# A recommendation tower's interaction layer rebuilt around pieces of 32 samples, with sums in 64 columns

### What is the reference?

```python
# 512 samples, 26 sparse features, tables of 64 columns; E = 128, PROJ = 32
e = stack([tbl_f[ids[:, f]] for f in range(26)], axis=1)        # 512 x 26 x 64
x = layer_norm(dense_t @ Wd.T, gd, bd)                          # 512 x 128
y = layer_norm(einsum('bnd,ed->bne', e, Ws), gs, bs)            # norm over 128
y = einsum('bne,pn->bep', y, Wsi)                               # 26 features -> 32
y = layer_norm(y, gsi, bsi)                                     # norm over 32
T = concatenate([x[:, None, :], swapaxes(y, 1, 2)], axis=1)     # 512 x 33 x 128
Z = einsum('bnd,bmd->bnm', T, T)                                # 33 x 33 interactions
out = layer_norm(Z[:, TRIL_I, TRIL_J] @ Wl.T, gl, bl)           # 528 pairs -> 512, 384 used
h = concatenate([out[:, :384], dense], axis=1)                  # 512 x 640
h = relu(h @ W_top1 + b_top1); h = relu(h @ W_top2 + b_top2)
return h @ W_top3
```

### Which lines change?

The sum over the features and the embedding change places. The rows are scaled first, by a deviation taken from a product with the centred weight's Gram matrix (64 columns a chunk), then summed over the features (`mix`, 64 columns stationary, two halves of 16 samples on two halves of the partitions), and only the sums are embedded (`embed`). Their bias is added by VectorE as it reads PSUM (`biased`). All 104 row chunks have their own buffers. The work is cut into 16 pieces of 32 samples, and the stages of a piece are spread over following steps. The interactions take two samples per product, 64 columns stationary and 67 moving; every pair is kept once (`low_columns`, `fold`), so that the linear stage has four products and a fifth (`linear`). TensorE products with slices of the identity move the interactions between partitions (`relay`) in place of VectorE copies and DMAs. There is no loop any more. The diff, cut to its core:

```diff
             pool.wait_ge(idx_ready, 1)
-            for k in range(NBLK):
-                for c in range(NC):
-                    if k and c % 2 == 0:
-                        pool.wait_ge(r_done, NPAIR * (k - 1) + c // 2 + 1)
+            for i in range(NPIECE):
+                for n, c in enumerate(piece_chunks(i)):
+                    g = chunk(i, c)
                     pool.indirect_dma_start(
-                        out=rows[:, c // 2, (c % 2) * D:(c % 2 + 1) * D], out_offset=None, in_=tables,
-                        in_offset=bass.IndirectOffsetOnAxis(ap=idx[:, NC * k + c:NC * k + c + 1], axis=0),
-                    ).then_inc(gathered[c // 2], 16)
+                        out=rows[:, g, :], out_offset=None, in_=tables,
+                        in_offset=bass.IndirectOffsetOnAxis(ap=idx[:, g:g + 1], axis=0),
...
+            def turn(i):
+                if i >= 1:
+                    pe.wait_ge(r_sb, i)
+                cs = piece_chunks(i)
+                for j in range(len(gathered[i])):
+                    pe.wait_ge(gathered[i][j], 16 * len(cs[2 * j:2 * j + 2]))
+                    c = min(chunk(i, cs[0]) + 2 * j, chunk(i, cs[-1]) - 1)
+                    got = nc.tensor.transpose(pR[:, P * j:P * (j + 1)], rows[:, c:c + 2, :], ident)
+                got.then_inc(r_done, 1)
+            def weigh(i):
+                pe.wait_ge(r_sb, i + 1)
+                if i >= 1:
+                    pe.wait_ge(v_mul, i)
+                n = len(piece_chunks(i))
+                for j in range(len(gathered[i])):
+                    w = D * min(2, n - 2 * j)
+                    got = mm(pV[:, P * j:P * j + w], rowsT[:, i % 2, P * j:P * (j + 1)], gram[:, P - w:P],
+                             start=True, stop=True)
+                got.then_inc(v_done, 1)
+            def mix(i):
+                pe.wait_ge(r_scaled, i + 1)
+                if i >= 1:
+                    pe.wait_ge(u_sb, i)
+                both = [list(bank_parts(2 * (i % 2) + h)) for h in range(2)]
+                assert len(both[0]) == len(both[1])
+                for n in range(len(both[0])):
+                    for h in range(2):
+                        c, k, a, w = both[h][n]
+                        got = mm(pU[D * h:D * (h + 1), PJ * a:PJ * (a + w)], rows[:, chunk(i, c), :],
+                                 wexp[:, c, k:k + w, :], start=n == 0, stop=n == len(both[0]) - 1,
+                                 skip_group_check=True)
+                got.then_inc(u_done, 1)
+            def embed(i):
+                pe.wait_ge(u_sb, i + 1)
+                if i >= 1:
+                    pe.wait_ge(t_bias, i)
+                for h in range(2):
+                    got = mm(pY[:, 512 * h:512 * (h + 1)], wsg[D * h:D * (h + 1), :], uT[D * h:D * (h + 1), :],
+                             start=True, stop=True)
+                got.then_inc(y_done, 1)
+            def interact(i):
+                pe.wait_ge(t_scaled, i + 1)
+                if i >= 1:
+                    pe.wait_ge(z_fold, i)
+                if i >= PPB and i % PPB == 0:
+                    pe.wait_ge(n_sb, i // PPB)
+                for g in range(NG):
+                    for h in range(2):
+                        t = PS // 2 * i + 2 * g + h
+                        got = mm(pZ[64 * h:64 * h + 64, P * g + LEAD:P * g + GAP], T[:, t, SC:], T[:, t, :],
+                                 start=True, stop=True)
+                got.then_inc(z_done, 1)
+            def relay(k):
+                pe.wait_ge(z_fold, PPB * (k + 1))
+                if k >= 1:
+                    pe.wait_ge(o_sb, k)
+                for s in range(4):
+                    for r in range(2):
+                        got = mm(pZ[PJ * r:PJ * (r + 1), P * s + GAP:P * s + GAP + BG], ident[:, PJ * s:PJ * (s + 1)],
+                                 zf[:, k % 2, :, 0, LEAD + (2 if r else s % 2)], start=True, stop=True)
+                got.then_inc(n_done, 1)
+                for s in range(4):
+                    for r in range(4):
+                        got = mm(pM[PJ * r:PJ * (r + 1), P * s:P * (s + 1)], ident[:, PJ * s:PJ * (s + 1)],
+                                 zf[:, k % 2, :, 1 + s % 2, QC * r:QC * (r + 1)].rearrange("p g c -> p c g"),
+                                 start=True, stop=True)
+                got.then_inc(m_done, 1)
+            def linear(k):
+                pe.wait_ge(m_sb, k + 1)
+                for c in range(QC):
+                    mm(pM[:], zr[:, c, :], wg[:, c, :], start=c == 0, stop=False)
+                pe.wait_ge(n_sb, k + 1)
+                mm(pM[:], z9[:, samples(k)], w9c[:], start=False, stop=True).then_inc(l_done, 1)
...
+            for i in range(LAST):
+                if i < NPIECE:
+                    turn(i)
+                if 0 <= i - 1 < NPIECE:
+                    if i == 1:
+                        pe.wait_ge(wexp_ready, 1)
+                    mix(i - 1)
+                if i < NPIECE:
+                    weigh(i)
+                for k in range(NBLK):
+                    if i == fold_step(k) + 1:
+                        relay(k)
+                    if i == fold_step(k) + 2:
+                        turn_upper(k)
+                    if i == fold_step(k) + 3:
+                        second_layer(k)
+                if 0 <= i - 1 < NPIECE:
+                    if i == 1:
+                        pe.wait_ge(wsg_ready, 1)
+                    embed(i - 1)
+                if 0 <= i - 2 < NPIECE:
+                    if i == 2:
+                        pe.wait_ge(xcol_sb, 1)
+                    interact(i - 2)
+                if i == S_STEP:
+                    shift_rows()
+                if i == ROW_STEP:
+                    single_rows()
+                for k in range(NBLK):
+                    if i == fold_step(k) + 1:
+                        if k == 0:
+                            pe.wait_ge(w9_ready, 1)
+                            pe.wait_ge(wg_ready, QC)
+                        linear(k)
+                    if i == fold_step(k) + 2:
+                        if k == 0:
+                            pe.wait_ge(ld_w1, 16 * (USED + DENSE) // P)
+                            pe.wait_ge(ld_w2, 16)
+                        first_layer(k)
+                    if i == fold_step(k) + 3:
+                        answer(k)
         @block.scalar
...
+            def low_columns(i):
+                act.wait_ge(z_done, i + 1)
+                k, g = i // PPB, NG * (i % PPB)
+                if k >= 2 and i % PPB == 0:
+                    act.wait_ge(m_done, k - 1)
+                a.copy(zf[:, k % 2, g:g + NG, :, :],
+                       pZ[:].rearrange("p (g h q) -> p g h q", g=NG, q=PJ)[:, :, 0:3, 0:HC]).then_inc(z_low, 1)
...
+            for i in range(LAST + 1):
+                if i < NPIECE:
+                    turned(i)
+                for k in range(NBLK):
+                    if i == fold_step(k) + 2:
+                        upper_norm(k)
+                    if i == fold_step(k) + 3:
+                        first_relu(k)
+                    if i == fold_step(k) + 4:
+                        answered(k)
+                if 0 <= i - 1 < NPIECE:
+                    sums(i - 1)
+                if i == 0:
+                    dense_columns()
+                if i < NPIECE:
+                    row_deviation(i)
+                for k in range(NBLK):
+                    if i == fold_step(k) + 1:
+                        single_columns(k)
+                    if i == fold_step(k) + 2:
+                        upper_turned(k)
+                    if i == fold_step(k) + 3:
+                        second_relu(k)
+                if 0 <= i - 1 < NPIECE:
+                    squares(i - 1)
+                if 0 <= i - 2 < NPIECE:
+                    low_columns(i - 2)
+                if 0 <= i - 1 < NPIECE:
+                    deviation(i - 1)
+                if i == WL_STEP:
...
+            def row_variance(i):
+                m = len(piece_chunks(i))
+                dve.wait_ge(v_done, i + 1)
+                v.tensor_tensor(prod[:, 0:m, :], pV[:, 0:D * m].rearrange("p (c d) -> p c d", d=D), rows_of(i),
+                                ALU.mult).then_inc(v_mul, 1)
+                dve.wait_ge(v_mul, i + 1)
+                if i >= 1:
+                    dve.wait_ge(r_std, i)
+                v.tensor_reduce(out=rvar[:, 0:m], in_=prod[:, 0:m, :], op=ALU.add, axis=AX.X).then_inc(r_var, 1)
+            def rows_scaled(i):
+                m = len(piece_chunks(i))
+                dve.wait_ge(r_std, i + 1)
+                v.reciprocal(rrs[:, 0:m], rsd[:, 0:m]).then_inc(r_inv, 1)
+                dve.wait_ge(r_inv, i + 1)
+                v.tensor_tensor(rows_of(i), rows_of(i), rrs[:, 0:m].unsqueeze(2).to_broadcast([P, m, D]),
+                                ALU.mult).then_inc(r_scaled, 1)
+            def biased(i):
+                dve.wait_ge(y_done, i + 1)
+                if i >= 1:
```

(155 more changed lines are left out.)

552 lines of the change are left out of this document (227 added, 325 removed).

### What does the profiler show before the change?

How to read it: one execution, slowest core, us unless ns; L and a number is a source line. 1 busy time by engine, 2 the same in 40 slices (tenths; PEclk the granted TensorE clock), 3 DMA queues, 4 the chain that set the end, 5 groups by cost and what they waited for, 6 DMA issues and landing times.

```text
span 265.1 us, 5053 instructions
## 1 busy us (share of the span) xinstructions
PE 184.7 (70%) x1804; PEld 134.3 (51%) x1804; DVE 128.7 (49%) x388; ACT 145.7 (55%) x585; POOL 101.8 (38%) x108
## 2 busy tenths in 40 slices
PE   0468302027977496787798698889899799886865
PEld 0346301013246275574556597555698466762363
DVE  5804000013279735969543467954367964683000
ACT  0255001028357856676768657886988797740132
POOL 4877777716172724745474455640000000000000
PEclk9999955556997957759999899999999999997999
DMA  6465112104310100111110001110000000000000
GB/s 163 122 157 171 41 25 64 29 11 113 119 20 10 27 10 17 26 18 22 22 22 16 19 20 23 24 20 0 0 0 2 3 2 1 4 5 3 0 2 0
DMA packets 7765, 8.97 MB, mean 34 GB/s; under 512 B 3617, under 2 KB 4769, under 8 KB 7746
## 3 DMA queue, kind: packets, MB, share of 16 engines
q0 software_dynamic: 3328, 3.41, 6.9%
q1 hardware_dynamic: 4418, 5.31, 6.8%
HBM read 8.59 MB, written 0.00 MB: 32 GB/s over the span
## 4 chain that ended last, share of the span: by engine, by line
PE 46%; issue 20%; ACT 15%; DVE 10%; another core or an unknown queue 8%; ACTq 0%; DVEq 0%
PE pU L324 11%; PE pT L369 10%; DVE zr L568 6%; PE pY L300 5%; PE pZ L315 5%; PE pU L343 3%; ACT yn L440 3%; PE pU L408 3%; ACT junk L456 2%; PE pV L343 2%; PE pU L350 2%; ACT znT L495 1%; PE pU L328 1%; DVE t L579 1%
## 5 line engine op out<-in xcount | busy, mean ns | idle before, releaser
L279 POOL DMA_INDIRECT rows<-in_tables,idx x104 | 101.6, 977 | 74.4 <-PE pY L304 35.6
L369 PE MATMUL pT<-wexp,yn 128*128 128x192 f32 (+4 forms) x256 | 53.7, 347 | 9.1 <-issue 8.0
L369 PEld LDWEIGHTS pT<-wexp,yn 128*128 128x128 f32 x256 | 44.2, 224 | 15.9 <-issue 11.2
L300 PE MATMUL pY<-wsc,rowsT 128*128 128x256 f32 x96 | 37.6, 480 | 17.9 <-issue 15.9
L579 DVE SCALAR_TENSOR_TENSOR t<-pT,cols,bias 128x512 f32<-128x512 f32 x32 | 23.7, 740 | 29.3 <-remote 25.8
L440 ACT ACTIVATE yn<-pY,yrs 128x128 f32<-128x128 f32 x96 | 29.9, 366 | 11.6 <-DVE yrs L555 8.4
L324 PE MATMUL pU<-wg,zr 128*128 128x512 f32 x64 | 32.2, 628 | 3.7 <-DVE zr L568 3.3
L464 ACT COPY rowsT<-pY 128x128 f32<-128x128 f32 x48 | 12.0, 251 | 39.5 <-remote 21.9
L300 PEld LDWEIGHTS pY<-wsc,rowsT 128*128 128x128 f32 x96 | 19.4, 235 | 26.2 <-issue 25.8
L315 PE MATMUL pZ<-T 128*32 128x34 f32 x1024 | 18.8, 204 | 19.8 <-issue 19.7
L568 DVE COPY zr<-zs 32x128 f32<-32x128 f32 x128 | 29.5, 231 | 1.7
(11 more groups left out here) (98 smaller groups left out, 203.2 us busy)
## 6 DMA issues: line engine op xcount, KB each, us to landing
wl_sb<-in_wl SPq DMA_DIRECT2D x4, 512.0 KB
rows<-in_tables,idx POOLq DMA_INDIRECT x104
w_sb<-in_w SPq DMA_DIRECT2D x5, 256.0 KB
dense_sb<-in_dense_t SPq DMA_DIRECT2D x1, 512.0 KB
w_sb<-in_w SPq DMA_DIRECT2D x1, 512.0 KB
z<-zs SPq DMA_DIRECT2D x32, 4.0 KB
wsi_sb<-in_wsi_rows SPq DMA_DIRECT2D x1, 208.0 KB
wd_sb<-in_wd_t SPq DMA_DIRECT2D x1, 128.0 KB
```

The lines of the kernel that those rows point to most:

```text
L279: pool.indirect_dma_start(out=rows[:, c // 2, (c % 2) * D:(c % 2 + 1) * D], out_offset=None, in_=tables, in_offset=bass.IndirectOffsetOnAx ...
L300: mm(embedded(j), rowsT[:, j, :], wsc[:], start=True, stop=True).then_inc(y_done, 1)
L369: got = mm(pT[m % 2][:, PJ * (a - SBANK * m):PJ * (z + 1 - SBANK * m)], yn[:, j, c % 2, :], wexp[:, c % TW, a - lo:z + 1 - lo, :], start=f ...
```

### How fast was the old version?

| | |
|---|---|
| time, median of 3 runs | 217.96 us (217.24 to 220.89) |
| span of the profiled execution | 265.1 us |
| mean granted TensorE clock in it | 0.884 |
| TensorE matmul busy | 184.7 us (70%) |
| ScalarE busy | 145.7 us (55%) |
| VectorE busy | 128.7 us (49%) |
| GpSimd busy | 101.8 us (38%) |
| chain that ended last | PE 46%, issue 20%, ACT 15%, DVE 10% |

### What did the forecast say?

The prediction took VectorE with its round trips to ScalarE to bound the kernel, 8.4 us a step: 17 steps 143 us, plus set-up 18 and tail 23, gave 184 us, between 166 and 204.

### Faster or slower?

Slower: a run takes 2.0% more time than it did.

The changed kernel took 224.13 us (221.12 to 224.71, 4 runs), the kernel before 218.62 us (217.24 to 220.89) beside it: a ratio of 1.0203, 95% interval 1.0126 to 1.0279. The forecast was 184 us. The redesign is 1.3 to 2.8% slower, and 40 us above what was expected of it. Times are medians of all executions of a kernel, but ratios, and times marked "for the ratio", leave out its slow executions, those over 1.5% above its fastest.

What follows compares the result with a forecast made beforehand.

Steps and rivals of the forecast that it cites:

- VectorE bounds each step, 8.4 us: Steady steps: VectorE with its round trips to ScalarE bounds each step at 8.4 us, over 17 steps.
- 7 to 8 us of TensorE work in a piece: Steady steps: TensorE's estimated work per piece of 32 samples, 7 to 8 us.
- the 143 forecast: Stretch of the pieces: 17 steps of 8.4 us, together 143 us.
- strongest way to the other side: Steps: halves run one after the other, each upper stage delays the next piece; 11 us steps, about 228 us; slower 0.05.
- two products on different halves of the output partitions overlap: TensorE's sums: two halves run side by side, read from 64 earlier interaction records of 34 columns ending in 0.76 us.
- less for the sums and the linear stage: TensorE: sums use 64 columns, two halves side by side; the linear stage takes five products instead of nine.
- Set-up: 18 us forecast: Before the steps: a set-up of about 18 us, with gathers and dense part in line.
- Tail: 23 us forecast: Behind the steps: a tail like the old kernel's, 25 us in its window, of which 23 us are kept.
- the gathers do not bound: Gathers: they no longer wait for anything; 104 of 977 ns are 102 us, 6.3 us a piece, so no bound.

### Why was the prediction wrong?

**The main cause.** The redesign hardly lowers the work of TensorE (busy 173.8 us before, 167.5 us after), and it bunches that work, so that a block of 128 samples takes 40 to 42 us in both kernels. TensorE's upper stages (the relay, which moves the interactions between partitions, the linear stage, the first layer) stand in program order between two pieces: with them left out for three of four blocks the kernel took 196.5 us, and with the same work spread over four steps, the embedding product ahead of it, 210.3 us, against 224.1 us.

**The step that failed: "VectorE bounds each step, 8.4 us".** The prediction put 7 to 8 us of TensorE work in a piece and concluded that VectorE's 8.4 us hides it. Measured were 33.65 us of TensorE in four steps, and as 11.5, 10.1, 7.3 and 4.9 us. On average that is 8.4 us, more than estimated and already more than the 8.1 us that a step took without the upper stages. The two heavy steps were 11.5 and 11.9 us long, the two light ones 8.4 and 7.8 us: they gave nothing back. The stretch of the pieces was 169.2 us instead of the 143 forecast. Without the upper stages of three blocks it was 141.2 us, and with them spread over four steps 153.9 us. So of the 28 us that the sum had no term for, 15.3 came from how the work was placed, and 12.7 remained with it spread, when TensorE was busy for 34.1 of 35.4 us a block. The size of VectorE's loop was forecast closely, 8.4 us for a plain step that measured 8.1. The prediction named as its strongest way to the other side a step of 11 us and 228 us, and gave slower 0.05: of the two conditions of that rival, the halves did overlap, but each upper stage does delay the next piece.

**Right: two products on different halves of the output partitions overlap.** With the same products issued half by half instead of in turns the sums over the features of a piece took 1.80 instead of 1.26 us, the interactions 1.91 instead of 1.16 us, and the kernel 232.7 instead of 224.1 us.

**Right: less for the sums and the linear stage; left out: what was put in their place.** By groups of matmuls in a second profile of the old kernel and in the new one, the sums fell from 50.9 to 22.2 us, and the linear stage from 38.9 (34.8 + 4.1) to 18.9 us (14.8 + 4.1). But embedding rose from 36.7 us (34.2 + 2.5) to 43.6 us (23.7, and 19.9 for the weighing product), the interactions from 12.4 to 20.4 us, and the relay is new with 10.8 us (8.1 + 2.7). All of TensorE's groups together fell from 206.4 to 181.7 us. Groups overlap in the old kernel by 32.6 us (206.4 less the 173.8 busy) and in the new one by only 14.2, and that is why the busy time fell by only 6.3 us. The prediction names neither the relay nor the first layer in its estimate of TensorE's work.

**Set-up: 18 us forecast, 25.6 us measured.** TensorE made two 512-column products for the bias (3.75 us) ahead of the dense part, and transposed the first rows at 21.8 us, behind all of the dense part. With this rearranged the first step began at 22.1 us, still behind the dense part's last product, and the time fell by about 3 us. One-time weight work in the early steps cost more: dealing part of it out took about 5 us off. **Tail: 23 us forecast, 27.5 us measured**, at a granted clock of 0.85; here the upper stages of the last block have no pieces beside them. Set-up, steps and tail, 7.6 + 26.2 + 4.5 = 38.3 us, are the whole distance from 184 to the span of 222.3 us.

**Right, but by luck: the gathers do not bound.** The forecast counted GpSimd's busy time, 6.3 us a piece; it was 106.5 us, 6.7 us a piece. But 0.30 us lie between one gather and the next, 31.4 us in all, so that they ran from 3.3 to 141 us, 8.6 us a piece. That is more than the 8.4 us of the step that was forecast. In the changed kernel, with 17 steps of 9.95 us on average, no wait of TensorE was for rows; with the set-up rearranged TensorE waited 3.9 us for them.

**The bias on VectorE.** Its add costs 1.22 us a piece. Moved to TensorE as a product with one row it cost 1.98 us for the two products at a granted clock of 1.00, and the kernel took 244.4 us; the embedding product then also waited until the sums in PSUM were scaled.

**What stays open.** The mean granted clock was 0.908 in the profile of the changed kernel and 0.938 in the second one of the old; no run isolates what that is worth, and it may hold some of the 2% between the two. What bounds a plain step of 8.1 us is open too: in the kernel without the upper stages, VectorE's fold (0.43 us, it merges the two kept parts of the interactions) was moved to where VectorE waited for ScalarE's square, and a step became only 0.15 us shorter, the kernel slower (ratio 0.915 against 0.900). How much of the 13.8 us came from spreading, and how much from the embedding product going first, was not told apart.

### What carries over to other kernels?

Where engines take their work in program order, bound each step, not the average: write down for each step of the pipeline what each engine has in it, and take the sum of the largest. In the four steps here that is 11.5 + 10.1 + 8.1 + 8.1 = 37.8 us, an estimate from the measured busy times and the plain step, against 39.6 measured; TensorE's average gives 33.7. Count for an engine the time between its instructions too (the gathers: 8.6 us a piece, not 6.7). Work that comes once per block belongs spread over all steps of the block, cut to what the bounding engine leaves free; here this turned a kernel that was 2% slower than the old one into one 3.7% faster, and with set-up, weights and tail treated alike 8.7% faster (199.9 us). Before filling a gap of one engine, follow what its new first instruction waits for on the others: a VectorE operation of 0.43 us, moved into a gap of 1.1 us, cost 11 us, because ScalarE's copy, which it needs, came to stand ahead of ScalarE's square and waited for TensorE (26.1 us in all, 3.4 before).

### What did the runs show of the hardware?

- Products with 64 rows of contraction on different halves of the array's rows overlap too: two of 512 float32 columns in 1.13 us, where two one-row products on the same row took 1.98 us. The Trainium skill says in "TensorEngine Tiling (Array Packing)", section "Gotcha 1: PSUM Pressure", that different row tiles write to different PSUM banks; here the two halves do, and the trace agrees with their running side by side. No run changed this alone.
- 16 products of 67 columns with 64 stationary columns took 1.16 us in turns and 1.91 us half by half: the gain is 1.6 times, not twice.
- In the changed kernel's first 20 us, with the granted clock at 1.00, products of 512 columns took 1,089 ns a record; later ones took 592 ns.
- GpSimd leaves 0.30 us between two gathers: 104 of them, 1,024 ns each, took 138 us.
- One profiled execution can be 46 us off: 265.1 us where the same kernel's second profile had 219.1 us and its timed runs a median of 218.6 us.
